# Last stage's query products by pairs of batches, and its query transposes behind the attention values

**Trace summary.** How to read it: one execution, slowest core, us unless ns; L and a number is a source line. 1 busy time by engine, 2 the same in 40 slices (tenths; PEclk the granted TensorE clock), 3 DMA queues, 4 the chain that set the end, 5 groups by cost and what they waited for, 6 DMA issues and landing times.

```text
span 233.6 us, 5415 instructions; the slowest of 8 cores (230.4 to 233.6 us)
## 1 busy us (share of the span) xinstructions
PE 224.0 (96%) x1990; PEld 191.9 (82%) x1990; DVE 139.0 (60%) x299; ACT 145.4 (62%) x485; POOL 133.8 (57%) x150
## 2 busy tenths in 40 slices
PE   3999999999999999999999999999999999899995
PEld 2877898888999887787888989887878997678894
DVE  3876665665647558256536365554573249988913
ACT  2497596785969423678838456392463448897760
POOL 2486789259797854036944906052824999942220
PEclk9998889999999999999999999999999999999999
DMA  2899989503826004000010000000000000000000
GB/s 68 169 240 271 218 221 246 164 4 94 204 62 143 3 0 126 3 1 0 7 39 3 0 3 0 3 1 0 20 0 1 3 0 0 3 0 3 17 20 28
DMA packets 11004, 13.94 MB, mean 60 GB/s; under 512 B 993, under 2 KB 7778, under 8 KB 10978
## 3 DMA queue, kind: packets, MB, share of 16 engines
q1 hardware_dynamic: 10832, 13.53, 22.8%
q10 hardware_dynamic: 146, 0.07, 0.1%
HBM read 13.27 MB, written 0.33 MB: 58 GB/s over the span
## 4 chain that ended last, share of the span: by engine, by line
PE 83%; DVE 5%; POOL 5%; ACT 3%; DMA 2%; issue 1%; ACTq 0%; POOLq 0%; DVEq 0%
PE pAB L737 23%; PE pS L737 15%; PE pY L737 13%; PE pO L737 11%; PE pT_ L737 7%; PE pO L867 4%; PE pT_ L867 3%; PE pT_ L1119 2%; DMA ident<-in_ident 2%; PE pY L1119 1%; POOL q_rest L375 1%; POOL prob L402 1%; POOL q_lo L375 1%; PE pS L973 1%; ACT prob L548 1%
## 5 line engine op out<-in xcount | busy, mean ns | idle before, releaser
L402 POOL TENSOR_TENSOR prob<-prob,rden 128x512 f32<-128x512 f32 x40 | 41.0, 1041 | 50.1 <-DVE rden L1295 49.7
L548 ACT ACTIVATE prob<-pAB,nmx 128x128 f32<-128x128 f32 x80 | 28.1, 376 | 5.8 <-DVE nmx L1287 5.8
L548 ACT ACTIVATE prob<-pS,nmx 128x128 f32<-128x128 f32 x80 | 28.4, 421 | 0.0
L548 ACT ACTIVATION_READ_ACCUMULATOR prob<-pS,nmx 128x1 f32 x80 | 21.0, 263 | 0.0
L1287 DVE TENSOR_REDUCE nmx<-pAB 128x4 f32<-128x512 f32 x20 | 12.9, 686 | 10.0 <-PE pAB L737 10.0
L548 ACT ACTIVATION_READ_ACCUMULATOR prob<-pAB,nmx 128x1 f32 x80 | 17.3, 216 | 0.0
L539 ACT ACTIVATE pT<-pO 128x512 f32<-128x512 f32 x10 | 6.0, 603 | 14.7 <-PE pO L867 14.7
L1282 DVE COPY kT<-pAB 128x512 f32<-128x512 f32 x10 | 6.9, 692 | 12.9 <-PE pAB L737 12.9
L698 ACT ACTIVATE prob<-prob 128x1024 f32<-128x1024 f32 x10 | 10.6, 1061 | 5.7 <-DVE prob L1448 5.7
L1282 DVE COPY kT<-pS 128x512 f32<-128x512 f32 x9 | 6.2, 691 | 13.2 <-PE pS L737 13.2
L539 ACT ACTIVATE vz<-pO 128x512 f32<-128x512 f32 x10 | 6.0, 598 | 12.2 <-PE pO L867 12.2
(11 more groups left out here) (303 smaller groups left out, 689.4 us busy)
## 6 DMA issues: line engine op xcount, KB each, us to landing
staging<-in_k SPq DMA_DIRECT2D x5, 320.0 KB, 4.2
staging<-in_v SPq DMA_DIRECT2D x4, 320.0 KB, 4.5
staging<-in_q SPq DMA_DIRECT2D x3, 320.0 KB, 7.1
strA<-in_wo SPq DMA_DIRECT2D x1, 800.0 KB, 10.1
strB<-in_wo SPq DMA_DIRECT2D x1, 800.0 KB, 8.5
staging<-in_q_rest SPq DMA_DIRECT2D x3, 240.0 KB, 6.5
row<-in_rows SPq DMA_DIRECT2D x1, 640.0 KB, 11.1
staging<-in_w SPq DMA_DIRECT2D x2, 320.0 KB, 3.3
```

The lines of the kernel that those rows point to most:

```text
L402: pool.tensor_tensor(v, v, rden[:, u % 2, hh, :].unsqueeze(2).broadcast_to([P, B, N]), ALU.mult).then_inc(norm_done, 1)
L548: last = nc.scalar.activation(prob[:, u % 2, hh, b * N:(b + 1) * N], duo[u % 2][hh][:, b * N:(b + 1) * N], ACT.Exp, bias=nmx[:, u % 2, hh, ...
```

**Timings so far.**

| | before |
|---|---|
| timed runs, median (lowest to highest) | 234.06 us (233.78 to 234.23), 3 runs |
| span of the profiled execution, slowest core | 233.6 us (8 cores: 230.4 to 233.6) |
| busy PE / DVE / ACT / POOL | 224.0 / 139.0 / 145.4 / 133.8 us |
| chain of waits, whole span | PE 83%, DVE 5%, POOL 5%, ACT 3%, DMA 2% |
| granted TensorE clock, cores 0 and 1 / the others | 0.988 / 1.000 |

**Reference program.**

```python
def _L1_xattn_ref(hidden_states, encoder_hidden_states, Wq, Wk, Wv, Wk_ip, Wv_ip, Wo, bo):
    # hidden_states: (32, 128, 160), the output of a transformer block (two attentions, GEGLU)
    # encoder_hidden_states: (32, 128, 256); 20 heads of 8
    q = _split_heads(hidden_states @ Wq.T, H)
    k = _split_heads(text @ Wk.T, H);      v = _split_heads(text @ Wv.T, H)
    out_text = _merge_heads(_attend(q, k, v, sm_scale))
    k_ip = _split_heads(ip @ Wk_ip.T, H);  v_ip = _split_heads(ip @ Wv_ip.T, H)
    out_ip = _merge_heads(_attend(q, k_ip, v_ip, sm_scale))
    out = (out_text + out_ip) @ Wo.T + bo
    return out + residual
```

**Change tried.**

- The two 32-row rests of a pair of batches are put on partitions 0 to 31 and 32 to 63 of one tile (`xTr`): ACT makes them with two copies of 32x128 in place of one of 32x256. The rest of Wq is loaded twice, once for each of these partition ranges (`rest1`).
- `queries` does a pair of batches: main, main, then rest, rest in the two ranges. Before it was main, rest, main, rest.
- The queries of batch 3 go to bank pO in place of the second part of pY1. The value products also write pO, so the first of them now waits for all four low parts (`q_split`).
- In round 2, ACT does the high parts of batches 2 and 3 ahead of the copies of the turned probabilities.
- In rounds 3 to 5, PE does the query transposes after the round's value products in place of ahead of them.

```diff
-        rest1 = sb("rest1", [CR, C])
+        rest1 = sb("rest1", [2 * CR, C])
-        xTr = staging[0:CR, T:2 * T]
+        xTr = staging[0:2 * CR, T:T + 2 * N]
-        q_at = [pS0[:, 0:C], pS1[:, 0:C], pY1[:, 0:C], pY1[:, C:2 * C]]
+        q_at = [pS0[:, 0:C], pS1[:, 0:C], pY1[:, 0:C], pO[:, 0:C]]
...
-            sp_eng.dma_start(rest1[:, :], l1_wq[P:C]).then_inc(wB_in, 16)
+            for k in range(2):
+                sp_eng.dma_start(rest1[k * CR:(k + 1) * CR, :], l1_wq[P:C]).then_inc(wB_in, 16)
...
@@ ACT, input_copies(i)
-                nc.scalar.activation(xTr[:, t], x_banks[i][0:CR, HT:T], ACT.Copy).then_inc(xT_done, 1)
+                for k in range(2):
+                    last = nc.scalar.activation(xTr[k * CR:(k + 1) * CR, i * N:(i + 1) * N],
+                                                x_banks[i][0:CR, (2 + k) * N:(3 + k) * N], ACT.Copy)
+                last.then_inc(xT_done, 1)
...
@@ ACT, rounds
-                if 0 <= r - LAG1_T < ROUNDS:
-                    turned_copies(r - LAG1_T)
                 if r == 2:
                     for b in range(2, B):
                         query_high(b)
+                if 0 <= r - LAG1_T < ROUNDS:
+                    turned_copies(r - LAG1_T)
...
@@ PE
-            def queries(b):
-                if b % 2 == 0:
-                    pe.wait_ge(xT_done, b // 2 + 1)
-                if b == 0:
+            def queries(i):
+                pe.wait_ge(xT_done, i + 1)
+                if i == 0:
                     pe.wait_ge(kT1_done, GROUPS)
-                    pe.wait_ge(wB_in, 16 * 3)
-                t = slice(b * N, (b + 1) * N)
-                mm(q_at[b], xT[:, t], wq_main, b < 3, False)
-                mm(q_at[b], xTr[:, t], rest1[:, :], False, b != 2).then_inc(q_full, 1)
+                    pe.wait_ge(wB_in, 16 * 4)
+                for b in range(2 * i, 2 * i + 2):
+                    mm(q_at[b], xT[:, b * N:(b + 1) * N], wq_main, True, False)
+                for k in range(2):
+                    rows = slice(k * CR, (k + 1) * CR)
+                    mm(q_at[2 * i + k], xTr[rows, i * N:(i + 1) * N], rest1[rows, :], False, True).then_inc(q_full, 1)
...
@@ PE, window_values(w)
+                if w == 0:
+                    pe.wait_ge(q_split, B)
...
@@ PE, feed-forward, t == 1
-                    for b in range(2):
-                        queries(b)
+                    queries(0)
@@ PE, rounds
                 if r == 2:
-                    for b in range(2, B):
-                        queries(b)
-                if 3 <= r < 6:
-                    query_transposes(r)
+                    queries(1)
...
                 if 0 <= r - LAG1_V < ROUNDS:
                     for i in range(r - LAG1_V in SPLIT_ROUNDS, 2):
                         window_values(2 * (r - LAG1_V) + i)
+                if 3 <= r < 6:
+                    query_transposes(r)
```

**Estimate beforehand.** PE was taken as limit up to 191 us and from 201.16 to 228 us, DVE from 191.8 to 200; gains 0.5 + 0.4 = 0.9 us, 234.06 - 0.9 = 233.15 us, range 232.6 to 233.8.

**Outcome.** Run time stayed within half a per cent, down by 0.34%.

| | before | after |
|---|---|---|
| ratio of the times, 95% interval | 1 | 0.9966 (0.9952 to 0.998) |
| the same in us of the 234.06 us of before | 234.06 | 233.3, that is 0.8 less |
| span of the profiled execution, slowest core | 233.6 us | 231.7 us (8 cores: 229.5 to 231.7) |
| busy PE / DVE / ACT / POOL | 224.0 / 139.0 / 145.4 / 133.8 us | 221.0 / 139.0 / 145.8 / 134.0 us |

A second comparison, on another occasion, gave 0.9955 (0.9942 to 0.9968). The ratios use runs in which no die ran at a lowered clock; a median over all runs would not show this change. Nor do the two spans: core 0 of the kernel before was granted a clock of 0.81 between 20 and 30 us, before anything that the change touches, and core 2 after was not. What the change did is read between marks inside the last stage, and there all eight cores agree within 0.03 us.

What follows compares the result with a forecast made beforehand.

Steps and rivals of the forecast that it cites:

- The first stretch: PE-bound part up to 191 us: fewer 128/32-row changes and overlapping rests in the first pair of query products save 0.5 us.
- the overlap: First pair of query products: its two rests, on different rows, may run at once, worth up to 0.27 us.
- The join: Between DVE's and PE's limiting stretches, about 200 us: high parts first remove DVE's 0.36 us idle; PE resumes 0.4 us earlier.
- this gap: PE's 0.81 us wait for the low parts in round 3, said to shrink only by what those gain.
- The transposes behind the values: PE, rounds 3 to 5: bring nothing by themselves, since the value products still wait for the low parts through pO.
- The way to the other side: ACT, rounds 3 to 5: query copies wait for PE's values, holding back exponentials; ends at 235.0 us; chance of slower 0.05.

**Why the prediction was right in its result, and where a step of it failed.**

**The outcome.** Forecast was 233.15 us, 0.9 us less; timed was 0.8 us less in one comparison and 0.45% (some 1.05 us) in another, and the trace has 1.05 us between the first query product and the end. The main cause is the first pair of query products, which stands on PE where PE has no gap: it fell from 1.76 us to 1.11 up to the start of what follows, and with the pair-wise products alone the kernel took 0.9972 (0.9956 to 0.9987) of the time before. The other 0.4 us came in round 2. That second part is read from the traces: the intervals of 0.9972 and of the full change, 0.9955 (0.9942 to 0.9968), overlap.

**The first stretch: right mechanism, undersized.** The prediction took 0.57 us as the price of alternating between 128 and 32 rows, gave half of it back to the new order (0.3 us), allowed up to 0.27 us for the overlap, and summed to 0.5. With both rests on one row range, so that only the order differed from before, the stretch from the first query product to DVE's first maximum was 5.56 us in place of 5.95, a gain of 0.39; two row ranges brought 0.26 more (5.30), nearly all that was allowed for them. So two changes of height saved are worth 0.39 us and not 0.3. Part of that miss could be read before: from start to start the pair took 1.76 us, where four products of one kind take 1.10, so four changes cost 0.66 us and not 0.57, and two of them 0.33. With the overlap at its full 0.27 us that sum is 0.60; measured was 0.65. The timelines of core 2 of the kernel after, first PE at the second pair of query products, then the weight loads (PEld) at the first pair:
```profile
196.18 0.40 PE L741 MATMUL pY<-rest,staging 32*128 32x160 f32 x1
196.19 0.40 PE L741 MATMUL pO<-rest,staging 32*128 32x160 f32 x1
196.42 0.29 PE L741 MATMUL pY<-rest,staging 32*128 32x160 f32 x1
196.43 0.29 PE L741 MATMUL pO<-rest,staging 32*128 32x160 f32 x1
```
```profile
184.95 0.60 PEld L741 LDWEIGHTS pS<-strB,staging 128*128 128x128 f32 x4
185.72 0.30 PEld L741 LDWEIGHTS pS<-rest,staging 32*128 32x128 f32 x4 [0.17 <-issue]
186.19 0.19 PEld L741 LDWEIGHTS pAB<-n_hi,q_hi 128*128 128x128 f32 x1 [0.17 <-issue]
```
In the second pair the rests of the two batches start 0.01 us apart; in the first, both together take 0.47 us from their start to the next step (185.72 to 186.19). Each change between 128 and 32 rows leaves the weight load idle for 0.17 us, which neighbours of one shape do not show; the new order has two such changes for a pair of batches where the old one had four. The Trainium skill, TensorEngine Tiling (Array Packing), section Tiling Modes, says that changing the tiling mode drains TensorE, while different tiles can load weights and multiply in parallel. The trace agrees with both halves: 0.17 us of idle weight load at each change, and two rests that start 0.01 us apart.

**The join: right in size by luck, wrong in its cause. This is the step that failed.** In round 2 ACT copies the high parts of the queries, which DVE needs for the low parts, and makes the turned copies, which empty the banks that PE's next transposes of probabilities write. The prediction said that with the high parts ahead of the turned copies DVE's 0.36 us of idle time goes and PE comes 0.4 us earlier, and that the shorter second pair of query products "falls ahead of this gap and gives nothing". DVE's idle time did go, with ACT's order alone: the low parts began 7.98 us after DVE's first maximum, 8.41 before, and no later than in the full change (7.98). But on the cores that kept their clock that kernel gained only 0.07 us, since the turned copies were pushed back and PE's probability transposes waited 0.78 us for them. So low parts that come 0.4 us earlier are not what brings PE forward 0.4 us. With the shorter second pair beside ACT's order and the order of all other steps as before, the gain was 0.44 us; with the shorter second pair and ACT's old order it was 0 in this stretch. The two need each other: the second pair must be over about when the exponential ends (ACT idle 0.29 us otherwise), or the high parts, and with them the turned copies, start late (the turned copies 7.7 us after the first maximum with ACT's order alone, 7.3 in the full change). The kernel before shows it too, core 0, PE at the end of the second pair:
```profile
198.28 0.53 PE L737 MATMUL pY<-rest,staging 32*128 32x160 f32 x2
198.74 0.74 PE L737 MATMUL pAB<-v_lo,c_all 128*128 128x512 f32 x2
```
The exponential ended at 198.56 us there, and the last rest of the second pair gave way to the next product only at 198.74. The prediction looked at the wait that the rows showed (low parts, 0.81 us) and not at the one that the swap would make (turned copies): PE's gap did not shrink but grew, from 0.8 to 1.0 us, and moved ahead of the transposes of probabilities. What it gained is the 0.66 us by which the second pair was over earlier, less the 0.2 us by which PE then waited longer. The move of batch 3's queries to bank pO goes with the shorter second pair in all these kernels and was not run by itself.

**The transposes behind the values: right.** The prediction said that they bring nothing by themselves. With them put back ahead, the time from the first query product to DVE's last addition is 0.05 us shorter (44.58 against 44.63 us), and the timed ratio the same (0.9954 against 0.9955).

**The way to the other side.** Query copies held back by the values, and exponentials behind them, were priced at about 1 us in each of two rounds (234.06 plus 2.0 less the gains of 0.9 is 235.2 us, a little more than the 235.0 stated). ACT had the slack that was read: its idle time before the exponential of round 3 went from 1.16 us to 0.37 (0.70 with the transposes put back ahead), and what reached PE was one wait of 0.2 us and 0.1 us of time.

**What nobody forecast.** With ACT's order alone the kernel was slower than before, 1.0032 (1.0009 to 1.0055), because TensorE's clock fell to 1.2 GHz for some 3 us on a part of the cores, right behind the 0.78 us wait. The full change has a wait of 1.03 us at the same place and hardly shows it (2 of 40 core spans with a mean clock under 0.996, against 20 of 88). Nor is the length of the wait what decides: with both rests on one row range the wait is again 0.77 to 0.78 us, and the clock stayed at 1.00 there on all eight profiled cores. Of the kernels with a wait at this place, the one that dropped is the only one whose second pair of query products, just ahead, alternates between 128 and 32 rows; whether that matters was not tested, and the cause stays open.

**What to carry to other kernels.**

Group matmuls by the number of rows that they use, and put short ones on different row ranges of the array and into different banks where they can overlap; count the changes of height in the list, at the price that the rows show for them. When a step is moved ahead of another on a busy engine, write down who waits for the one that was moved back: a swap that removes the wait shown in the trace can make another that was hidden behind it. And test parts of a change in pairs, not only alone: here, in round 2, the shorter second pair gave nothing without ACT's order, ACT's order alone lost time, and the two together gave 0.44 us.

**What the runs showed of the hardware.**

- Two fp32 matmuls of 32 rows by 160 columns (two instructions each) took 0.73 us on one row range and 0.47 us on two, up to the start of what followed them.
- A change between 128 and 32 rows leaves the weight load idle for 0.17 us each time; a run of matmuls of 128 rows shows no such gap, nor do weights of 96 rows between ones of 128. The value products, whose weights have 128 rows and 32 columns, show 0.17 us on the way in (at 199.41 us on core 2 after) and 0.20 us on the way out (at 200.42).
- A wait of 0.78 us on PE was followed, on three of eight cores, by a stretch of some 3 us at a granted clock of 0.50 that cost 1.6 us; the other five cores, with the same wait within 0.01 us, kept 1.00 there. Waits of 1.02 to 1.05 us in three sibling kernels, and one of 0.77 to 0.78 us in a fourth, showed no such stretch on any of the profiled cores.
